# Second-layer bias of a mixture-of-experts block added per token instead of per slot

**Profiler page.** One profiled execution on the slowest core, in us unless ns is written; L12 is line 12 of the kernel. 1 busy time (PEld: TensorE's weight loads), 2 busy tenths in 40 slices (PEclk: granted clock), 3 DMA queues, 4 the chain that ended last, 5 costly groups with the idle time before them and its releaser, 6 DMA issues. The chain is left out here.

```text
span 665.5 us, 15458 instructions
## 1 busy us (share of the span) xinstructions
PE 591.0 (89%) x4980; PEld 398.9 (60%) x4980; DVE 455.9 (69%) x1059; ACT 409.9 (62%) x1236; POOL 388.1 (58%) x404
## 2 busy tenths in 40 slices
PE   5689999999999999989989988998897979999970
PEld 4245456556456546546555645646786869999860
DVE  5477777686857986866787675786767646655754
ACT  3365775675764775765467566465565647777750
POOL 0746444656843467965467798524656777755550
PEclk9879999999999999998999989899999989999995
DMA  7113122322311221121121222121003434322424
GB/s 248 65 64 125 64 94 84 107 94 79 111 67 44 77 84 64 64 90 56 61 79 64 91 79 73 64 76 50 26 22 110 130 108 118 103 77 74 165 69 158
DMA packets 41682, 57.82 MB, mean 87 GB/s; under 512 B 8323, under 2 KB 23955, under 8 KB 41347
## 3 DMA queue, kind: packets, MB, share of 16 engines
q1 hardware_dynamic: 35138, 45.23, 21.1%
q0 software_dynamic: 5600, 10.43, 4.4%
q10 hardware_dynamic: 864, 1.18, 0.5%
HBM read 28.56 MB, written 16.56 MB: 68 GB/s over the span
## 5 line engine op out<-in xcount | busy, mean ns | idle before, releaser
L785 ACT ACTIVATE p_sb<-pair,row_max 128x128 f32<-128x128 f32 (+3 forms) x256 | 132.7, 527 | 50.5 <-DVE row_max L1008 50.2
L1008 DVE TENSOR_REDUCE row_max<-pair 128x2 f32<-128x256 f32 (+3 forms) x128 | 104.8, 820 | 47.5 <-PE pair L617 46.7
L1415 POOL TENSOR_TENSOR qk<-raw,rot_s 128x512 f32<-128x512 f32 x64 | 82.7, 1292 | 88.0 <-PE pair L617 69.1
L1410 POOL TENSOR_TENSOR raw<-raw,rope 128x512 f32<-128x512 f32 x64 | 85.8, 1341 | 61.8 <-DMA rot_s<-raw 61.3
L614 PE MATMUL pair<-qk 64*128 64x384 f32 (+3 forms) x512 | 107.9, 499 | 6.5 <-DVE vo L991 5.0
L1472 POOL DMA_INDIRECT yk<-vo,row_of x79 | 83.3, 1055 | 42.3 <-issue 17.8
L629 PE MATMUL turned<-ident,p_sb 128*128 128x128 f32 x640 | 97.0, 283 | 9.6 <-ACT pt_all L794 4.9
L629 PEld LDWEIGHTS turned<-ident,p_sb 128*128 128x128 f32 x640 | 72.8, 143 | 33.3 <-ACT p_sb L785 14.4
L836 ACT ACTIVATE qk<-pair,raw 128x128 f32<-128x128 f32 x212 | 60.6, 369 | 33.4 <-PE pair L469 31.0
L645 PE MATMUL bank<-pt_all,vo 128*64 128x256 f32 (+3 forms) x512 | 76.7, 442 | 3.6 <-issue 3.6
L745 ACT ACTIVATE raw<-bank,bqk 128x512 f32<-128x512 f32 x64 | 44.1, 689 | 50.6 <-PE bank L469 47.1
(11 more groups left out here) (234 smaller groups left out, 1192.6 us busy)
## 6 DMA issues: line engine op xcount, KB each, us to landing
rot_s<-raw SPq DMA_DIRECT2D x128, 128.0 KB, 2.0
vo<-xg SPq DMA_DIRECT2D x79, 80.0 KB, 1.9
fw<-in_w SPq DMA_DIRECT2D x16, 258.0 KB, 2.9
stage<-in_w SPq DMA_DIRECT2D x16, 256.0 KB, 2.6
xg<-in_dummies SPq DMA_DIRECT2D x7, 480.0 KB, 4.5
ot<-yk SPq DMA_DIRECT2D x8, 256.0 KB, 4.5
xg<-in_blank SPq DMA_DIRECT2D x16, 80.0 KB
yk<-vo,row_of POOLq DMA_INDIRECT x79, 2.4
```

The source lines that it names most:

```text
L785: A(p_sb[i][a][:, 0:n], pair[i % 2][:, a, 0:n], ACT.Exp, bias=row_max[u % 2][:, k:k + 1], scale=-1.0, accum_out=row_sum[u % 2][:, k:k + 1] ...
L1008: v.tensor_reduce(row_max[u % 2][:, 2 * i:2 * i + 2], pair[i % 2][:, :, 0:(i + 1) * 128], axis=AX.X, op=ALU.min).then_inc(maxed, 1)
L1410: g.tensor_tensor(raw[m][:, :], raw[m][:, :], rope[:, 0, :], ALU.mult).then_inc(cos_done, 1)
L1415: g.tensor_tensor(qk[:, u % 2, m, :], raw[m][:, :], rot_s[m][:, :], ALU.add).then_inc(rot_sum, 1)
```

**Timings so far.**

| what | value |
| --- | --- |
| runs | 661.0, 660.79, 662.81 us; median 661.0 us |
| profiled execution, its own time | 667.35 us |
| span of the profile | 665.5 us |
| mean granted TensorE clock | 0.965 |
| TensorE busy | 591.0 us (89%) |
| VectorE busy | 455.9 us (69%) |
| ScalarE busy | 409.9 us (62%) |
| GpSimd busy | 388.1 us (58%) |
| TensorE's share of the chain that ended last | 25% |

**Task.**

```python
logits = -dist2 + jnp.einsum('bld,ed->ble', x, rw) + rb
topv, topi = jax.lax.top_k(logits, TOP_K)                 # 4 of 16
w = jax.nn.softmax(topv, axis=-1)
hidden = gelu(jnp.einsum('bld,efd->blef', x, w1) + b1)
exp_out = jnp.einsum('blef,edf->bled', hidden, w2) + b2   # b2: 16 x 128
fused = jnp.sum(w[..., None] * take(exp_out, topi), axis=2)
x = x + gb * fused
```

**Change tried.** The bias row of the block's expert, split in two 16-bit parts and picked by a one-hot vector, no longer starts the second layer's accumulation. For each batch a job "gates" transposes the gates of 512 tokens to 16 rows of 512, VectorE copies them out of PSUM, a job "bias" multiplies them with the 16 x 128 biases, and VectorE multiplies the result by the modulation gate and adds it to the tokens. The jobs stand at iterations 29, 33, 37, 41, 45, 49, 53 and 57; VectorE takes them up at its iterations 31 and 35, 39 and 43, 47 and 51, 55 and 59. The biases are loaded as they are.

```diff
+for batch in range(B):
+    TAIL[29 + 8 * batch] = ("gates", batch)
+    TAIL[33 + 8 * batch] = ("bias", batch)
...
-        b2_rows = late(E, f16)[0:2 * NX, :]
+        b2_rows = late(E)[0:NX, :]
+        gate_rows = w_hi[0:NX, 0, :].bitcast(f32)
...
-            sp.dma_start(b2_rows, b2_flat.rearrange("n x e -> (n x) e")).then_inc(b2_here, 16)
+            sp.dma_start(b2_rows, b2).then_inc(b2_here, 16)
...
-                        sp.wait_ge(owner_ready, 2 * phase + 2)
+                        sp.wait_ge(mid_free, JOB_DONE[("table", phase)])
...
+                elif kind == "gates":
+                    b = job[1]
+                    pe.wait_ge(w4_ready, b + 1)
+                    pairs = rows_of(b)[:, :, 2 * E:ROW].bitcast(f32).rearrange("p t (x two) -> p t x two", two=2)
+                    for t in range(QT):
+                        last = mm(bank[0][0:NX, t * 128:(t + 1) * 128], pairs[:, t, :, 1], ident[:, :], start=True, stop=True,
+                                  skip_group_check=True)
+                elif kind == "bias":
+                    pe.wait_ge(b2_here, 16)
+                    for t in range(QT):
+                        toks = slice(t * 128, (t + 1) * 128)
+                        last = mm(bank[0][:, toks], gate_rows[:, toks], b2_rows, start=True, stop=True, skip_group_check=True)
...
-                if J in FROM:
-                    pe.wait_ge(mid_free, JOB_DONE[("table", FROM.index(J))])
-                if J == 0:
-                    pe.wait_ge(b2_here, 16)
                 pe.wait_ge(gelu_done, J * FT + FT)
                 dst = bank[2 + J % 2][:, 0:E]
-                mm(dst, hot[:, J:J + 1].broadcast_to([2 * NX, 128]), b2_rows, start=True, stop=False)
                 for f in range(FT):
                     cols = slice(f * 128, (f + 1) * 128)
-                    last = mm(dst, g_f32[J % GR][:, cols], w2_now[J % W2R][:, cols], start=False, stop=f == FT - 1)
+                    last = mm(dst, g_f32[J % GR][:, cols], w2_now[J % W2R][:, cols], start=f == 0, stop=f == FT - 1)
...
-                v.tensor_copy(owner[0:1, 1, j:j + n], bank[0][0:1, 64:64 + n]).then_inc(owner_ready, 1)
-                v.tensor_scalar(hot[:, j:j + n], bank[0][0:2 * NX, 0:n], at_16, 1.0 / WS, ALU.is_equal, ALU.mult).then_inc(mid_free, 1)
+                v.tensor_copy(owner[0:1, 1, j:j + n], bank[0][0:1, 64:64 + n]).then_inc(mid_free, 1)
...
+            def take_gates(b):
+                dve.wait_ge(mid_ready, JOB_AT[("gates", b)])
+                v.tensor_copy(gate_rows, bank[0][0:NX, :]).then_inc(mid_free, 1)
+
+            def add_bias(b):
+                dve.wait_ge(gates_kept, 2)
+                dve.wait_ge(mid_ready, JOB_AT[("bias", b)])
+                if b:
+                    dve.wait_ge(bias_added, b)
+                total = mid[:, :].rearrange("p (t e) -> p t e", t=QT)
+                tiles = x_tok[:, b * QT:(b + 1) * QT, :]
+                v.tensor_tensor(total, bank[0][:, :].rearrange("p (t e) -> p t e", t=QT),
+                                gate_b[:, b, :].unsqueeze(1).broadcast_to([128, QT, E]), ALU.mult).then_inc(mid_free, 1)
+                dve.wait_ge(mid_free, JOB_DONE[("bias", b)])
+                v.tensor_tensor(tiles, tiles, total, ALU.add).then_inc(bias_added, 1)
```

More of the change, by code:

```diff
@@ L118, in sem @@
             return ctx.enter_context(nc.semaphore(name))
-        b2_flat = nc.dram_tensor("b2_flat", (2, NX, E), f16).ap()
         xg = nc.dram_tensor("xg", (NX * REGION + PHASES[2] * 128, ROW // 2), u32).ap()
@@ L150, in adaln_block @@
         silu_b = early(B * 128).rearrange("p (b e) -> p b e", b=B)
-        b2_raw = early(E)[0:NX, :]
-        b2_hl = early(2 * E, f16)[0:NX, :].rearrange("x (n e) -> x n e", n=2)
         EARLY_EXPERT = at[0] // (2 * REC)
@@ L234, in adaln_block @@
         fill_at = sb("fill_at", [1, NX], u32)
-        hot = sb("hot", [2 * NX, BLOCKS], f16)
         pair_of = sb("pair_of", [128, BLOCKS + 1, 2])
@@ L298, in adaln_block @@
         fill_ready, filled, taken_own = sem("fill_ready"), sem("filled"), sem("taken_own")
-        b2_hi_done, b2_split, b2_out, b2_here = sem("b2_hi_done"), sem("b2_split"), sem("b2_out"), sem("b2_here")
+        b2_here, bias_added = sem("b2_here"), sem("bias_added")
         scattered = [sem(f"scattered{b}") for b in range(B)]
@@ L325, in early_parts_used @@
             engine.wait_ge(split_lo, 3)
-            engine.wait_ge(b2_out, 16)
             engine.wait_ge(wide_mm, 4)
@@ L375, in _ @@
             sp.dma_start(num[:, :], numbers).then_inc(ld_k, 16)
-            sp.dma_start(b2_raw[:, :], b2).then_inc(ld_k, 16)
             sp.dma_start(stage[:, 0:F], w12[0, :, 0:F]).then_inc(fw_ld, 16)
@@ L395, in next_expert @@
                 sp.dma_start(stage[:, 0:F], w12[e, :, 0:F]).then_inc(fw_ld, 16)
-                if e == EARLY_EXPERT - 1:
-                    sp.wait_ge(b2_split, 1)
-                    sp.dma_start(b2_flat.rearrange("n x e -> x n e"), b2_hl[:, :, :]).then_inc(b2_out, 16)
                 if e == EARLY_EXPERT:
@@ L595, in job_on_pe @@
                     pe.wait_ge(found_ready, job[1] + 1)
-                    mm(bank[0][0:2 * NX, 0:n], found[0:n, 0:1].broadcast_to([n, 2 * NX]), ident[0:n, 0:n], start=True, stop=True)
-                    last = mm(bank[0][0:2 * NX, 64:64 + n], found[0:n, 1:2].broadcast_to([n, 2 * NX]), ident[0:n, 0:n],
-                              start=True, stop=True, skip_group_check=True)
+                    mm(bank[0][0:1, 0:n], found[0:n, 0:1], ident[0:n, 0:n], start=True, stop=True)
+                    last = mm(bank[0][0:1, 64:64 + n], found[0:n, 1:2], ident[0:n, 0:n], start=True, stop=True, skip_group_check=True)
+                elif kind == "gates":
[10 more added lines that the diff above has]
+                        last = mm(bank[0][:, toks], gate_rows[:, toks], b2_rows, start=True, stop=True, skip_group_check=True)
                 last.then_inc(mid_ready, 1)
@@ L878, in _ @@
                     ln_round(b + 1)
-                if b == 0 and hp == 6 and i == 0:
-                    act.wait_ge(ld_k, 16 * 6)
-                    A(b2_hl[:, 0, :], b2_raw[:, :], ACT.Copy, scale=WS).then_inc(b2_hi_done, 1)
                 if b and hp == 3 and i == 2:
@@ L1205, in take_table @@
                 n, j = PHASES[phase], FROM[phase]
-                at_16 = num[0:2 * NX, 5 * NX + QT * TOPK + 1:5 * NX + QT * TOPK + 2]
                 dve.wait_ge(mid_ready, JOB_AT[("table", phase)])
                 v.tensor_copy(owner[0:1, 0, j:j + n], bank[0][0:1, 0:n]).then_inc(owner_ready, 1)
-                v.tensor_copy(owner[0:1, 1, j:j + n], bank[0][0:1, 64:64 + n]).then_inc(owner_ready, 1)
-                v.tensor_scalar(hot[:, j:j + n], bank[0][0:2 * NX, 0:n], at_16, 1.0 / WS, ALU.is_equal, ALU.mult).then_inc(mid_free, 1)
+                v.tensor_copy(owner[0:1, 1, j:j + n], bank[0][0:1, 64:64 + n]).then_inc(mid_free, 1)
             def prepare(hp, i):
@@ L1217, in prepare @@
                 if hp == 1 and i == 0:
-                    dve.wait_ge(ld_k, 16 * 6)
+                    dve.wait_ge(ld_k, 16 * 5)
                     v.scalar_tensor_tensor(k_w[:, :], k_t[:, :], 2.0, rw_sb[:, :], ALU.mult, ALU.add).then_inc(keys_done, 1)
@@ L1226, in prepare @@
                     keep_size(1, i)
-                if hp == 7 and i == 0:
-                    dve.wait_ge(b2_hi_done, 1)
-                    v.scalar_tensor_tensor(b2_hl[:, 1, :], b2_raw[:, :], WS, b2_hl[:, 0, :], ALU.mult, ALU.subtract).then_inc(b2_split, 1)
             def follow(b, hp, i):
@@ L1265, in place_expert @@
                 if J in FROM:
-                    dve.wait_ge(owner_ready, 2 * FROM.index(J) + 2)
+                    dve.wait_ge(owner_ready, FROM.index(J) + 1)
                 e = dve.value_load(owner[0:1, 0, J:J + 1], min_val=0, max_val=NX - 1)
@@ L1382, in _ @@
                     take_table(2)
+                for batch in range(B):
+                    if J == 31 + 8 * batch:
+                        take_gates(batch)
+                    if J == 35 + 8 * batch:
+                        add_bias(batch)
                 if J == FIRST_SUM:
+                    dve.wait_ge(bias_added, B)
                     add_up(0, *SUMS[0][0])
```

**After the run.** New time over old: 0.9925, so faster.

The changed kernel takes 657.41 us (median of 14 runs) beside 662.74 us for the kernel before (14 runs). The ratio is 0.9925, with a 95% interval of 0.9896 to 0.9954, so it is faster, by about 5 us. The profiled execution took 658.31 us, with a span of 656.5 us.

The account below looks back on a forecast made before the run. TensorE was taken to set the pace in the last phase; -7.0 (later blocks) - 1.5 (early blocks) + 7.4 (jobs) + 0.1 (VectorE) = -1.0 us, from 661.0 to 660.0 us, range 657.2 to 663.2 us.

Parts of the forecast that it names:

- What sets the pace: From 543.45 to about 639 us the chain of waits runs through TensorE's second-layer products, block after block.
- The price of the product: Bias product ahead of each block's second layer: 0.16 us between starts, 0.14 us taken; fifty blocks after 543.45 give 7.0 us.
- the gap as an amount that stays: Part of the 0.16 us before the second layer may remain, as the change from half-width to full-width operands.
- The jobs: Eight TensorE jobs of four full-width products; seven at 1.05 us, with their boundaries, cost 7.4 us.
- the first gates job free: The first gates job falls before the wait that ends at 543.45 us, so it costs nothing.
- VectorE's passes: One copy and two passes per batch, some 2.1 us, two blocks of lead from the expert copies; counted as 0.1 us.
- the early blocks: Eleven blocks before the last batch's router logits, up to the product at 492.74 us, save 1.5 us.
- savings between there and the end of the wait: Between 492.74 and 543.45 us savings are worth nothing, as blank fills and a page load release TensorE.
- A result within 0.3%: Whole-kernel time within 0.3% of before, chance 0.46; faster by more 0.30, slower by more 0.24.
- The way that was named for a slower kernel: VectorE passes delay expert copies before the first layer, 2.8 us; each bias product returns only 0.11 us: 664.5 us.

**Why the prediction had the size wrong and most of the mechanism right.**

The main cause of the measured 5 us: the bias product of each block had cost TensorE 0.30 us, because its weights spanned 32 rows between products over 128 rows. With that product left out and nothing in its place the kernel took 646.32 us beside 661.68 us (ratio 0.9764, interval 0.9727 to 0.9802). The eight jobs and their passes, which the change puts in its place, take much of this back: between blocks 29 and 76, where seven of the jobs stand, the product's absence was worth 12.1 us and the change 3.4 us, so that 8.8 us came back. The rest of the distance between the two kernels is not put down to the jobs: 1.3 us of it lie in blocks 0 to 10, ahead of every job, where TensorE's granted clock fell in the profiled execution of the one (to 0.81 and 0.74 in two intervals) and stayed at 1.00 in that of the other.

**What sets the pace.** The prediction said that TensorE sets it in the last phase. That holds: outside the intervals with jobs or waits, blocks followed each other every 2.03 us before and 1.73 us after, back to back.

**The price of the product: the step that failed.** The prediction read it as 0.16 us, from the start of the product to the start of the second layer behind it, and took 0.14 us, 7.0 us for fifty blocks. The step between blocks fell by 0.30 us. The interval from the first transposition ahead to the second layer fell from 0.36 to 0.11 us, and the second layer itself went from 0.99 to 0.95 us. Of the missing 0.16 us, just under 0.10 lie ahead of the product: it started 0.15 us after the transposition before it, where two transpositions start 0.055 us apart, as the same timeline would have shown. Another 0.05 lie within the second layer, and the rest had been taken off the gap as an amount that stays. With the product spread over 128 rows, at the same operand width and in the same place, its price fell to 0.055 us and the kernel took 652.01 us beside 661.68 us (ratio 0.9859, interval 0.9798 to 0.9919). So 0.24 us of the 0.30 us came from the 32 rows. They do not come from few rows as such, but from the change of row count, as far as these traces show: the two transitions around the product are what is long. In a bias job of the kernel after, eight instructions of 32-bit operands over 16 rows follow each other: the first two start 0.21 us apart, the others 0.11 us, as in the second layer over 128 rows. Several 32-row products one behind the other were not tried. The Trainium skill says in "TensorEngine Tiling (Array Packing)", section "Key Properties", that changing the tiling mode drains TensorE; the trace agrees, as the instructions into and out of the 32-row product start some 0.15 us apart, and those among 128-row products 0.055 us apart. The Trainium skill says in "TensorE: Matmul & The Clock Gate", section "Why this matters for your kernels", that a single matmul with K = 32 (32 rows) takes the same time as one with K = 128. The recorded durations agree, 0.23 and 0.22 us; for the pace of the blocks, though, the product counted 0.30 us over 32 rows and 0.055 us over 128, and that measurement decides its price here.

**How much of it counts.** Of 47 x 0.299 = 14.1 us between blocks 29 and 76, 12.1 us showed with the product left out. The other 1.9 us lie in three intervals: 3.31 us instead of 3.28 us and 2.66 us instead of 2.02 us right after the wait for the fills, and 3.89 us instead of 3.53 us at the final sum of the first half. In the 2.66 us TensorE's granted clock was 0.64, and 1.00 in the 2.02 us of before; at the final sum it was 1.00 in both, and why that interval is longer stays open.

**The jobs.** Predicted were 7.4 us for seven jobs behind the wait, with the first gates job free. The three gates jobs lengthened their intervals by 1.08 us each and three bias jobs by 1.19 us each; the first bias job by 0.82 us over the same interval of the kernel without product and jobs (3.48 us at a granted clock of 0.83, and 2.66 us at 0.64). Together 7.6 us, close to the prediction. The bias job, over 16 rows, is 0.11 us dearer than the gates job over 128 rows. Some 0.09 us of it lie between its first two instructions, 0.21 us apart instead of 0.12; whether rows are the reason there too was not tried.

**VectorE's passes: a second step that missed.** The prediction held two blocks of lead for enough and took 0.1 us. The passes cost 1.01 us: after each pair of passes one interval was longer by 0.41, 0.34, 0.12 and 0.14 us, and all four went to 1.73 us when the passes were cut to one column. VectorE is busy for 20.93 of 30 us instead of 18.43 (20.75 with the product left out and no jobs), and 1.4 us of passes stand in a row. That the smaller slack is why the lead was not enough is argued, not shown.

**The account for blocks 29 to 76.** Product -12.1 us (14.1 us, of which 1.9 us do not show); jobs +7.6 us; passes +1.0 us; +0.1 us at the final sum. The sum is -3.4 us, and -3.38 us was measured.

**The rest.** For the early blocks the prediction took -1.5 us, and blocks 0 to 10 took 1.2 us less. That the two are near is luck: ten intervals at 0.30 us would be 3.0 us, so a price too low by half met a saving of which less than half showed. It called savings between there and the end of the wait worthless; 0.9 us showed there, and 1.06 us with the product left out. Some 0.35 us of it are the product of block 29 itself, which stands behind the wait: from the transposition to the second layer it was 0.54 us (543.45 to 543.99) and is 0.19 us (537.61 to 537.80). The remainder stays open. At the end 0.57 us were lost. That stretch took 23.68 us with the product left out, 24.12 us with it over 128 rows and 23.84 us with the jobs but without the passes, beside 23.70 us before and 24.27 us after, so the loss is not put down to the change.

In all -4.9 us from block 0 on, against a forecast of -1.0 us. The medians of the runs differ by 5.3 us, or 0.8%. A result within 0.3% had been called the likeliest; that 657.41 us still lies in the range of 657.2 to 663.2 us, 0.2 us from its end, owes more to the width of the range than to the sum.

The way that was named for a slower kernel, passes that delay the expert copies while most of the product's price stays, was half there: the delay did exist, but cost 1.0 us and not 2.8 us, and the whole 0.30 us of each product came back.

**What to carry to other kernels.**

Price a matmul by the distance between the starts of its two neighbours, with the same distance where it is absent beside it, and not by the distance to the next start alone. A small product with few rows amid products over 128 rows can be dear where it stands: filling its operands up to 128 rows took away 0.24 of 0.30 us per block here, with no new job on any engine, and its 652.01 us lie below the change's 657.41 us (their ratios to the kernel before, 0.9859 and 0.9925, have intervals that overlap slightly). Before replacing per-block work by jobs elsewhere, ask what makes the per-block work dear. And before reading a difference of a microsecond out of two traces, compare the granted clock of the two stretches: it moved single intervals by up to 1.3 us here.

**What the runs showed of the hardware.**

A product of 16-bit operands with a weight tile of 32 x 128 between tiles of 128 x 128 took 0.30 us of TensorE, and 0.055 us with a tile of 128 x 128, at a granted clock of 1.00 (the 2.4 GHz level) in both. The load itself was no slower (0.09 us over 32 rows, 0.10 us over 128): what grew were the gaps on either side.

TensorE's granted clock differed between executions at the same place of the program. In two neighbouring intervals of the early blocks it was 0.81 and 0.74 in the kernel after, and 1.00 in the kernel without the product. Within the first of them TensorE waits in both (busy for 2.56 of 4.94 us and for 1.89 of 4.26 us). The work was the same and took 7.83 us instead of 6.43 us; why the clock fell in one execution and not in the other stays open. At the low level (0.50, 1.2 GHz) the instructions of the second layer start 0.21 us apart, and 0.11 us apart at 1.00.
